# Layer one's relu: one sample-by-sample pass that writes x1 and the sums, in place of a whole pass and a second one for the sums

### What does this kernel compute?

```python
def _cin_layer(h, h0, W, b):
    Wr = W.reshape(W.shape[0], h.shape[1], h0.shape[1])
    x = jnp.einsum('bhd,bmd,ohm->bod', h, h0, Wr) + b[None, :, None]
    return jax.nn.relu(x)
h0 = inputs                                   # (1024, 32, 64), gathered rows
x1 = _cin_layer(h0, h0, W1, b1)
next_hidden, direct1 = x1[:, :64], x1[:, 64:]
direct2 = _cin_layer(next_hidden, h0, W2, b2)
z = jnp.sum(jnp.concatenate([direct1, direct2], axis=1), axis=-1)
h = jnp.concatenate([z, dense_ctx], axis=1)
h = jnp.maximum(h @ W_top1 + b_top1, 0.0)
h = jnp.maximum(h @ W_top2 + b_top2, 0.0)
y = h @ W_top3
```

### What was edited?

Each of the 16 pieces of layer one now writes its relu to `x1`, beside its sum; the whole pass `relu1` and its semaphore `x1_ready` are gone. SyncE waits for `sum1_done`, which the last of the 16 pieces raises, before it issues the copies of `x1`. `sum2` runs the same instructions as before, written in another way.

```diff
--- before.py
+++ after.py
@@ -159,7 +159,6 @@
         minus_ready, minus_used = sem("minus_ready"), sem("minus_used")
         summed_here = sem("summed_here")
         mm1_done, mm2_done = sem("mm1_done"), sem("mm2_done")
-        x1_ready = sem("x1_ready")
         x1_arr_here = [[sem(f"x1_arr_here{s}_{cp}") for cp in range(2)] for s in range(2)]
         sum1_done, sum2_done = sem("sum1_done"), sem("sum2_done")
         kept1, kept2 = sem("kept1"), sem("kept2")
@@ -217,7 +216,7 @@
                 if order == 0:
                     if exists(i, k, 2):
                         sp.wait_ge(z2_ready, PAIRS2 * (2 * i + k - 1))
-                    sp.wait_ge(x1_ready, 2 * i + k + 1)
+                    sp.wait_ge(sum1_done, 2 * i + k + 1)
                     for u in range(2):
                         sp.dma_start(x1_arr[0][s][:, u, :], repeated(u, 0, 32)).then_inc(x1_arr_here[s][0], 16)
                 else:
@@ -548,42 +547,30 @@
                     act.activation(z5_parts[64:128, :], z5, ACT.Copy, scale=-1.0).then_inc(z5_minus_ready, 1)
                 act.activation(z5_parts[0:64, :], z5, ACT.Copy).then_inc(z5h_ready, 1)
 
-            def relu1(i, k):
+            def relu_sums(ps, bias, sums, out):
+
+                for e in range(EX):
+                    half, at = divmod(e * D, HALF)
+                    last = act.activation(out(e), ps[:, half, at:at + D], ACT.Relu, bias=bias[:],
+                                          accum_out=sums[:, e:e + 1])
+                return last
+
+            def sum1(i, k):
 
                 act.wait_ge(mm1_done, 3 * (2 * i + k + 1))
                 if exists(i, k, 1):
                     for cp in range(2):
                         act.wait_ge(x1_arr_here[(k + 1) % 2][cp], (32, 64)[cp] * (i + (k + 1) // 2))
-                act.activation(x1[:], ps1[:].rearrange("p a n -> p (a n)"), ACT.Relu,
-                               bias=b1_sb[:]).then_inc(x1_ready, 1)
-
-            def relu_sums(ps, bias, sums, rows, begin=0, end=EX):
-
-                for e in range(begin, end):
-                    half, at = divmod(e * D, HALF)
-                    last = act.activation(ps[rows, half, at:at + D], ps[rows, half, at:at + D], ACT.Relu,
-                                          bias=bias[rows, :],
-                                          accum_out=sums[rows, e:e + 1])
-                return last
-
-            def sum1_begin(i, k):
-
-                act.wait_ge(x1_ready, 2 * i + k + 1)
-                if exists(i, k, 1):
                     act.wait_ge(kept1, 2 * i + k)
-                relu_sums(ps1, b1_sb, sums1, slice(0, P), 0, EX // 2)
-
-            def sum1_end(i, k):
-
-                relu_sums(ps1, b1_sb, sums1, slice(0, P), EX // 2, EX).then_inc(sum1_done, 1)
+                relu_sums(ps1, b1_sb, sums1, lambda e: x1[:, e * D:(e + 1) * D]).then_inc(sum1_done, 1)
                 act.wait_ge(sum1_done, 2 * i + k + 1)
                 act.activation(feat_b[:, bass.ds((2 * i + k) * EX, EX)], sums1[:], ACT.Copy).then_inc(kept1, 1)
 
             def sum2(i, k):
 
                 act.wait_ge(mm2_done, PAIRS2 * (2 * i + k + 1))
-                rows = slice(0, P)
-                relu_sums(ps2[k % 2], b2_sb, sums2, rows).then_inc(sum2_done, 1)
+                ps = ps2[k % 2].rearrange("p a n -> p (a n)")
+                relu_sums(ps2[k % 2], b2_sb, sums2, lambda e: ps[:, e * D:(e + 1) * D]).then_inc(sum2_done, 1)
                 act.wait_ge(sum2_done, 2 * i + k + 1)
                 act.activation(feat_a[:, bass.ds((2 * i + k) * EX, EX)], sums2[:], ACT.Copy).then_inc(kept2, 1)
 
@@ -622,16 +609,12 @@
                 copy_rot(i, k, 3)
                 high(i, k, 5)
                 if not last:
-                    relu1(i, k + 1)
-                    sum1_begin(i, k + 1)
-                    sum1_end(i, k + 1)
+                    sum1(i, k + 1)
                 high(i, k, 7)
 
             high16(0, 0)
-            relu1(0, 0)
             act.wait_ge(dense_here, 48)
-            sum1_begin(0, 0)
-            sum1_end(0, 0)
+            sum1(0, 0)
             phase(0, 0)
             phase(0, 1)
             with act.Fori(1, LOOPS) as i:
```

### What did one profiled run look like?

How to read it: one execution, slowest core, us unless ns; L and a number is a source line. 1 busy time by engine, 2 the same in 40 slices (tenths; PEclk the granted TensorE clock), 3 DMA queues, 4 the chain that set the end, 5 groups by cost and what they waited for, 6 DMA issues and landing times.

```text
span 2081.2 us, 27440 instructions
## 1 busy us (share of the span) xinstructions
PE 2039.7 (98%) x6876; PEld 1295.8 (62%) x6876; DVE 1985.7 (95%) x915; ACT 1698.3 (82%) x4942; POOL 1417.0 (68%) x832
## 2 busy tenths in 40 slices
PE   4999999999999999999999999999999999999998
PEld 1566666666666666666666666666666666666654
DVE  3999999999999999999999999999999999999991
ACT  2788888888888888888888888888888888888883
POOL 5676777777777777777777777767777777775430
PEclk9999999999999999999999999999999999999999
DMA  7788788788787787788788788888787787887840
GB/s 216 195 219 219 202 219 219 197 222 218 204 221 215 201 218 216 210 217 215 206 215 215 212 217 215 205 216 214 212 216 214 209 215 209 214 219 207 207 122 0
DMA packets 124049, 426.66 MB, mean 205 GB/s; under 512 B 25554, under 2 KB 25938, under 8 KB 115715
## 3 DMA queue, kind: packets, MB, share of 16 engines
q1 hardware_dynamic: 92562, 322.24, 53.1%
q0 software_dynamic: 31472, 104.25, 24.8%
HBM read 195.97 MB, written 12.60 MB: 100 GB/s over the span
## 4 chain that ended last, share of the span: by engine, by line
DVE 38%; PE 19%; issue 19%; DMA 13%; ACT 5%; SPq 4%; DVEq 1%; POOL 1%; ACTq 0%; POOLq 0%
DVE z L500 26%; PE ps L691 13%; DMA rot<-field_rows 10%; DVE z_low L461 6%; DVE z L452 4%; PE ps L669 4%; SPq L229 4%; ACT z_high L596 3%; DVE leftover L437 1%; ACT ps L564 1%; DMA z_parts<-leftover 1%; DMA fields<-field_rows 1%; PE ps L782 1%; DMA x_turned<-x 0%; PE ps L682 0%
## 5 line engine op out<-in xcount | busy, mean ns | idle before, releaser
L342 POOL TENSOR_TENSOR z_low<-z,z_high 128x2048 fp32r<-128x2048 f32 x128 | 593.3, 4635 | 268.4 <-ACT z_high L596 260.5
L596 ACT ACTIVATE z_high<-z 128x2048 fp32r<-128x2048 f32 x320 | 612.5, 1914 | 167.8 <-DVE z L500 167.7
L564 ACT ACTIVATE ps<-ps,b_sb 128x64 f32<-128x64 f32 x2048 | 599.9, 322 | 11.7 <-PE ps L691 7.1
L307 POOL DMA_INDIRECT gathered<-in_table,row_no x256 | 513.0, 2004 | 72.5 <-issue 65.2
L564 ACT ACTIVATION_READ_ACCUMULATOR ps<-ps,b_sb 128x1 f32 x2048 | 496.8, 243 | 0.0
L461 DVE TENSOR_TENSOR z_low<-z,z_high 128x2048 fp32r<-128x2048 f32 x192 | 468.2, 2438 | 14.7 <-ACT z_high L596 11.2
L669 PE MATMUL ps<-z,w_sb 128*128 128x512 f32 x1024 | 463.2, 595 | 6.7 <-ACT ps L564 4.4
L691 PE MATMUL ps<-z,w_sb 128*128 128x512 f32 x1024 | 462.1, 594 | 1.5 <-DVE z L500 1.5
L691 PE MATMUL ps<-z_high,w_high 128*128 128x512 f32 x1280 | 428.5, 456 | 0.0
L691 PE MATMUL ps<-z_low,w_high 128*128 128x512 f32 x1280 | 352.4, 397 | 2.6 <-POOL z_low L342 2.6
L691 PE MATMUL ps<-z_high,w_low 128*128 128x512 f32 x1280 | 350.1, 395 | 0.0
(11 more groups left out here) (55 smaller groups left out, 1319.4 us busy)
## 6 DMA issues: line engine op xcount, KB each, us to landing
rot<-field_rows SPq DMA_DIRECT2D x256, 512.0 KB, 6.5
x_arr<-x SPq DMA_DIRECT2D x128, 512.0 KB, 3.6
x_turned<-x SPq DMA_DIRECT2D x256, 256.0 KB, 4.4
zs<-z POOLq DMA_DIRECT2D x64, 1024.0 KB, 10.8
fields<-field_rows SPq DMA_DIRECT2D x63, 512.0 KB, 5.4
leftover<-field_rows SPq DMA_DIRECT2D x64, 256.0 KB, 7.1
z_parts<-leftover POOLq DMA_DIRECT2D x63, 256.0 KB, 6.9
field_rows<-gathered POOLq DMA_DIRECT2D x62, 128.0 KB, 3.9
```

The source lines that it names most:

```text
L307: pool.indirect_dma_start(gathered[:, j * D:(j + 1) * D], None, table, bass.IndirectOffsetOnAxis(ap=row_no[:, part, n:n + 1], axis=0)).the ...
L342: pool.tensor_tensor(z2_low[:, LOW_SLOT[p], :, :], z[:, SLOT2[p], :, :], z2_high[:, HIGH_SLOT[p], :, :].bitcast(F32), op=ALU.subtract).the ...
L564: last = act.activation(ps[rows, half, at:at + D], ps[rows, half, at:at + D], ACT.Relu, bias=bias[rows, :], accum_out=sums[rows, e:e + 1])
L596: act.activation(z2_high[:, HIGH_SLOT[p], :, :], z[:, SLOT2[p], :, :], ACT.Copy).then_inc(high_ready, 1)
```

### How long did it take before?

| what | value |
|---|---|
| time, median of 3 | 2079.21 us |
| the profiled execution's own time | 2082.92 us |
| its span | 2081.2 us |
| busy: PE, DVE, ACT, POOL | 98%, 95%, 82%, 68% |
| granted TensorE clock, mean | 0.997 |
| `relu1` L557: 64 passes | 1.10 us each (median) |
| `relu_sums` L564: 2048 pieces, 2048 reads of the accumulator | 322 and 243 ns each |
| landing after issue, median: `rot`, `x_arr`, `x_turned` | 6.5, 3.6, 4.4 us |
| idle VectorE before the first product that reads `x_arr` | 5.9 us, once |

### What was predicted before the run?

The prediction took TensorE and VectorE, both almost without a gap at about 31 us a phase, to set the pace. From 2079.2 us it took 3 and added 6 and 3.7: about 2086 us, within 2075 and 2110.

### Faster or slower?

The kernel now needs 12.5% more time.

The changed kernel takes 2342.35 us (median of 4 runs, 2330.39 to 2348.33) against 2081.38 us (median of 4, 2079.16 to 2084.16) for the kernel before in the same comparison. The ratio is 1.1252, 95% interval [1.1232, 1.1272]: 12.5% slower, far outside the forecast range. The span of the profiled execution is 2339.3 us against 2081.2, 258.1 us or 4.0 us a phase more.

The account below looks back on a forecast made before the run.

Parts of the forecast that it names:

- The saving on ScalarE: One 1.10 us pass a phase leaves ScalarE, 70 us in all; VectorE's recurring waits return 3 us, at most 7.1.
- How much later the copies start: SyncE's copies of `x1` wait for the last of 16 pieces and so start 3.7 us later.
- The start of the kernel: In the first chunk nothing hides the later copies, so 3.7 us are added once.
- most phases hold, but with about 1 us of room: Steady phases: transfers still land before their readers, with about 1 us of room in place of 3 or 4.
- 0.1 us a phase for transfers: Steady phases: waits from copies falling together with the accumulating DMA of `z_parts`, 0.1 us a phase, 6 us in all.
- The wait for `z_parts`: TensorE's waits for the accumulating DMA, 7.9 us before, now meeting the copies; such waits were counted at 6 us.
- The bad case that was priced: Crowded transfers cost every phase half a microsecond, giving a time near 2110 us.
- lateness by itself: Theory in the follow-up forecasts: only when the copies are issued counts; about 2410 us with only the copies' wait moved.
- crowding by itself: Theory in the follow-up forecasts: transfers going out together delay each other; about 2200 us with `x_arr` held back beside `x_turned`.

### Why was the prediction wrong?

**Main cause.** The change lets the copies of `x1` start only after ScalarE's 16 pieces, 3.7 us later than after the one whole pass; those of `x_turned`, which waited for the chunk's last product before too, start 2.3 us later. Moving that one wait in the otherwise untouched kernel gave 2341.23 us, and the full change gave 2342.35 us, against 2079 to 2081 us. Starting late, the 1 MB for `x_arr` and the 1 MB for `x_turned` go out as one block, together with GpSimd's stores and ahead of the load of `rot` and the accumulating DMA for `z_parts`. They, and the load of `rot` behind them, land after VectorE needs them: its waits for these transfers rose from 11.8 to 250.7 us, in a span that grew by 258.1 us.

**The saving on ScalarE: right.** The forecast said that hardly any of the 70 us lies on the path and counted 3 us, 7.1 at most. With the copies kept early and 14 of 16 pieces left out, some 260 us less work gave 4.6 us. It holds only while the copies go early: in the changed kernel the 16 pieces, 4.74 us a phase, are 13% of the chain that ended last.

**How much later the copies start: right.** The forecast was 3.7 us. In the traces they start 1.08 us after the `high` pass before and 4.80 us after it now.

**The start of the kernel: near in size.** The forecast added 3.7 us once. The first product that reads `x_turned` began at 55.08 us before and at 58.99 us after, 3.9 us later. Of these, 1.2 us were there before the first relu (an earlier product began at 36.47 before and 37.67 after), so that the change itself added about 2.7 us.

**The step that failed** is "most phases hold, but with about 1 us of room", with its 0.1 us a phase for transfers. The loss was 4.0 us a phase. VectorE waited 3.2 us a phase for `x_turned` (202.6 / 64), 0.5 for `x_arr` and 0.2 for `rot`. The 0.2 makes `rot` look harmless: its load, placed by the forecast 1.1 us ahead of its reader, lands last in most phases without stores (in one it was issued at 1004.44 and landed 8.1 us later, 0.08 us before its reader began), and the wait for `x_turned` just ahead, 1.76 us in that phase, hides most of its lateness. Two things were wrong in the step.

- Landing times were carried over from the kernel before as if they belonged to the transfer. They belong to the transfer and its neighbours. The issue of one `x_turned` copy went from a median of 0.61 to 1.35 us, its landing from 4.4 to 5.4 us, that of `rot` from 6.5 to 7.6 us; the last copy of `x_turned` in the phase at 1032.72 took 8.0 us. From the first issue of `x_turned` at 1032.72 to the start of its reader at 1046.90 it was 14.2 us; before, 10.7 us from 1008.74 to 1019.40 held it with nothing waiting. Holding `x_arr` back until it went out beside `x_turned`, with ScalarE's work as it was, cost 199 us by itself, although by the old landing times each copy was early enough. With `x_turned` alone late, by 2.3 us, it was 117 us.
- The room of `x_turned` against its reader was never worked out. The forecast placed `x_arr` (1014.1 against 1015.00) and `rot` (1020.5 against 1021.60) and passed over the copy between them, which became the longest wait. Worked out by the old times it would still have looked safe (an estimate: issued from 1010.5, the four in 3.07 us, landed 4.4 us after that at the latest, 1018.0 against a reader at 1019.40). So the first point is what made the miss.

**The wait for `z_parts`** was named as the likely place of the loss, 6 us for it and its like. In the changed kernel TensorE's weight loads waited 26.2 us for it, before 7.9: the right kind, a small part of the whole. It shows its weight where VectorE isn't held up by `x_turned`. With `x_turned` alone issued 2.3 us after the last product, TensorE's weight loads waited 97.6 us for `z_parts`, VectorE waited 51.2 us for `rot` and 40.2 us for TensorE, and the kernel took 2195.91 us.

**The bad case that was priced**, half a microsecond a phase and 2110 us, had the right mechanism at an eighth of its size, 0.5 against 4.0 us. A late product delays the `high` pass, the 16 pieces and so the next copies, and the chain that ended last runs through these pieces in phase after phase.

**What meets on the DMA engines.** With GpSimd's stores moved some 7 us ahead of the copies, the changed kernel took 2239.66 us, 103 us less, though those stores go through another engine's queue. Beside `x_turned` alone, as in the kernel before, they had cost no wait. This agrees with what the Trainium skill says in "DMA: Bandwidth & Descriptors", section "Issuing engines are not separate DMA queues": DMAs started by different engines run on the same 16 DMA engines and interleave there.

**What stays open.** The size of the loss, 4.0 us a phase, was not forecast by either simple theory: lateness by itself and crowding by itself both fell short, and how the 258 us divide between them is shown only in part by the 199, 117 and 103 us above. With the old pass kept as well, the copies started another 1.16 us later and the time was the same. That the greater distance from the stores made up for it (issue of four `x_turned` copies 5.39 in place of 8.94 us) is an inference from the two traces.

### What carries over to other kernels?

Before two passes are merged, ask which of their results is wanted first, and by whom: a cheap pass that publishes a tile early can be worth far more than the time it takes. A transfer's room is its start against its reader with the neighbours that it will have after the change, for every transfer of the group, not with its old landing time. ScalarE, with 18% of its time free, gave next to nothing back when it was relieved, 4.6 us of 2079, but what it signalled, and when, cost an eighth of the kernel.

### What did the runs show of the hardware?

SyncE's time to issue one DMA isn't fixed. Over the whole run, duration in ns min/median/max, first the kernel before, then the changed one:

```profile
L229 SPq DMA_DIRECT2D x_turned<-x x256: 551/606/2562, 41.8 to 2005.3; - x128
```

```profile
L228 SPq DMA_DIRECT2D x_turned<-x x256: 737/1350/3719, 46.8 to 2268.9; - x128
```

The copies are the same; with 1 MB of `x_arr` directly ahead of them the median issue takes over twice as long, and the longest 3.72 us. The start time isn't what does it: with `x_turned` alone 2.3 us late the median was 598 ns, with `x_arr` held back beside it 1316 ns. The issue itself became a piece of the chain.

TensorE's granted clock fell after it had been idle. Over the 26 us from 1026 to 1052 it was 0.94 on average. From 1049 to 1052, after the longest gap there, it was 0.50, the lower of its two levels (1.2 GHz), and from 1053 on 1.00, the upper (2.4 GHz). The eight matmuls that take 3.60 us elsewhere took 5.27:

```profile
1049.25 5.27 PE L674 MATMUL ps<-z,w_sb 128*128 128x512 f32 x8 [3.82 <-DVE z L499]
1054.35 3.60 PE L652 MATMUL ps<-z,w_sb 128*128 128x512 f32 x8
```

TensorE's busy time rose from 2039.7 to 2134.6 us with the same 6876 matmuls; those of the first line's kind, 1024 in number, make 74.4 of these 94.9 us (462.1 to 536.5). In the stretch shown the chain ran through the transfers and VectorE, not through these matmuls, and VectorE's waits for TensorE over the whole run rose only from 0.7 to 17.8 us. So the lower clock came after the waits and can account for a small part of the loss at most.
